# Ternary weights loaded ahead of the last expert group, causal keys in four single units, epsilon inside the aggregation

**Profiler page.** One profiled execution on the slowest core, in us unless ns is written; L12 is line 12 of the kernel. 1 busy time (PEld: TensorE's weight loads), 2 busy tenths in 40 slices (PEclk: granted clock), 3 DMA queues, 4 the chain that ended last, 5 costly groups with the idle time before them and its releaser, 6 DMA issues.

```text
span 163.2 us, 3290 instructions; the slowest of 8 cores (161.4 to 163.2 us)
## 1 busy us (share of the span) xinstructions
PE 152.2 (93%) x1262; PEld 120.7 (74%) x1262; DVE 94.1 (58%) x263; ACT 64.3 (39%) x184; POOL 13.8 (8%) x43
## 2 busy tenths in 40 slices
PE   7997999999999979899999998999999999899993
PEld 6763557999999968587567677987787668678671
DVE  0499972625251357649599644234996541889461
ACT  3346476121001084219794013204981032596120
POOL 2340015000000000120000010010000101210010
PEclk9999999999888999999999999999999999999999
DMA  4899999999999999885000000000000000000000
GB/s 76 241 320 310 324 371 343 322 323 343 353 329 342 292 277 398 272 191 204 0 4 0 0 2 4 0 0 4 0 0 4 0 0 0 6 0 0 4 2 32
DMA packets 6383, 23.24 MB, mean 142 GB/s; under 512 B 712, under 2 KB 2464, under 8 KB 5600
## 3 DMA queue, kind: packets, MB, share of 16 engines
q1 hardware_dynamic: 6368, 23.03, 44.3%
HBM read 22.90 MB, written 0.13 MB: 141 GB/s over the span
## 4 chain that ended last, share of the span: by engine, by line
PE 46%; DMA 29%; DVE 14%; issue 4%; ACT 2%; SPq 2%; POOL 1%; DVEq 0%; POOLq 0%
DMA arena<-in_w 21%; DMA arena<-in_mix 7%; PE PS L1229 5%; PE PS L1085 5%; PE PS L1372 3%; PE PS L1250 3%; DVE arena L749 3%; PE PS L1265 3%; PE PS L1309 2%; PE PS L1298 2%; PE PS L1283 2%; PE PS L1245 2%; PE PS L1035 2%; PE PS L1380 2%; DVE NM L799 2%
## 5 line engine op out<-in xcount | busy, mean ns | idle before, releaser
L1159 PE MATMUL PS<-XT,WE 128*128 128x128 f32 x200 | 25.1, 287 | 0.1
L1159 PEld LDWEIGHTS PS<-XT,WE 128*128 128x128 f32 x200 | 24.7, 202 | 0.5 <-issue 0.2
L1085 PE MATMUL PS<-ones 128*128 128x128 f32 x114 | 19.7, 303 | 1.1 <-DVE absum L682 1.1
L1085 PEld LDWEIGHTS PS<-ones 128*128 128x128 f32 x114 | 16.2, 205 | 4.9 <-issue 3.6
L542 ACT ACTIVATE WE<-PS,NM,RS 128x256 f32<-128x256 f32 x32 | 17.6, 578 | 5.0 <-DVE NM L801 2.7
L1229 PE MATMUL PS<-tables,WE 128*128 128x128 f32 x96 | 13.2, 277 | 1.0 <-ACT WE L542 0.6
L807 DVE TENSOR_REDUCE NM<-PS 128x2 f32<-128x512 f32 x16 | 9.9, 681 | 6.7 <-PE PS L1250 6.7
L1172 PE MATMUL PS<-WE,early 128*128 128x256 f32 x50 | 13.3, 411 | 0.2 <-DVE early L784 0.2
L507 ACT ACTIVATE early<-PS 128x512 f32<-128x512 f32 (+2 forms) x7 | 3.9, 551 | 23.9 <-PE PS L1159 23.9
L771 DVE SCALAR_TENSOR_TENSOR gated<-early,PS 128x512 f32<-128x512 f32 (+2 forms) x7 | 4.4, 629 | 15.3 <-ACT early L507 11.5
L817 DVE COPY WE<-PS 128x512 f32<-128x512 f32 x20 | 12.7, 668 | 0.3 <-PE PS L1229 0.3
(11 more groups left out here) (209 smaller groups left out, 258.3 us busy)
## 6 DMA issues: line engine op xcount, KB each, us to landing
WE<-in_experts SPq DMA_DIRECT2D x5, 1536.0 KB, 29.3
arena<-in_out SPq DMA_DIRECT2D x4, 640.0 KB, 18.5
arena<-in_mix SPq DMA_DIRECT2D x4, 576.0 KB, 10.5
arena<-in_wq SPq DMA_DIRECT2D x4, 512.0 KB, 13.4
arena<-in_w SPq DMA_DIRECT2D x1, 1408.0 KB, 35.0
WE<-in_experts SPq DMA_DIRECT2D x1, 1152.0 KB, 17.6
WE<-in_experts SPq DMA_DIRECT2D x1, 768.0 KB, 37.0
arena<-in_w3T SPq DMA_DIRECT2D x1, 640.0 KB, 32.9
```

Of the source, the lines that this page charges most:

```text
L1085: mm(PS[:, bank, 0:P], ones[:, :], ones[:, :], start=True, stop=True)
L1159: last = mm(PS[:, bank, f * P:(f + 1) * P], w[:, c, f * P:(f + 1) * P], XT[:, c, :], start=c == 0, stop=c == 1)
```

**Starting point.**

| what | value |
|---|---|
| time, median of 3 (lowest to highest) | 166.34 us (165.86 to 166.74) |
| the profiled execution: its time / span of its slowest core | 165.36 us / 163.2 us |
| spans of the eight cores | 161.4 to 163.2 us |
| TensorE matmul / VectorE / ScalarE / GpSimd busy | 93% / 58% / 39% / 8% of the span |
| transfers, mean over the span | 142 GB/s, 23.24 MB |
| transfers from 46 to 54 us / granted TensorE clock there | 334 GB/s / 0.81 |
| last expert group / w12 | 768 KB / 1408 KB |

**Task.**

```python
def _layernorm(x, axis=-1, eps=1e-05):
    m = jnp.mean(x, axis=axis, keepdims=True)
    v = jnp.var(x, axis=axis, keepdims=True)
    return (x - m) / jnp.sqrt(v + eps)

# ternary MLP: each weight matrix is scaled by the mean of its absolute values
def _quantize(w):
    gamma = jnp.mean(jnp.abs(w))
    return jnp.clip(jnp.round(w / (gamma + EPS)), -1.0, 1.0)
x1 = x @ _quantize(w1).T
x2 = x @ _quantize(w2).T
out = (jax.nn.sigmoid(x1) * x2) @ _quantize(w3).T

# causal attention: the keys depend on the context alone, not on x
kv = latent_kv @ Wkv_expand.T
k, v = jnp.split(kv, 2, axis=-1)
...
x = x + jnp.tanh(g_xattn[0]) * _L0_xattn_ref(ctx, _layernorm(x), ...)
x = x + jnp.tanh(g_ffn[0]) * _L0_ffn_ref(_layernorm(x), ...)        # 16 experts + shared
x = x + jnp.tanh(g_xattn[1]) * _L1_xattn_ref(_layernorm(x), ctx, ...)   # latent
x = x + jnp.tanh(g_ffn[1]) * _L1_ffn_ref(_layernorm(x), ...)        # ternary
x = x + jnp.tanh(g_xattn[2]) * _L2_xattn_ref(_layernorm(x), ctx, ctx, ...)   # shared (grouped)
x = x + jnp.tanh(g_ffn[2]) * _L2_ffn_ref(_layernorm(x), ...)        # LoRA mixture
x = x + jnp.tanh(g_xattn[3]) * _L3_xattn_ref(_layernorm(x), ctx, ...)   # causal
x = x + jnp.tanh(g_ffn[3]) * _L3_ffn_ref(_layernorm(x), ...)        # adapter mixture
```

**Modification.** w12 is issued ahead of the last expert group. The causal keys, two fills of two matmuls each, become four units: the first fill moves to bank 4 and to the latent turn (one unit ahead of it, one in place of two matmuls on ones), the second fill is begun after the ternary turn and ended in the slot of the old one, ahead of the shared turn. ScalarE copies the first fill out ahead of the latent attention. The aggregation reads a third triple of constants (0, 0, D * 1e-5) beside the two of the statistics, so that its variance contains epsilon; GpSimd's add is gone.

```diff
-    order += [(1, ("fold", "out", 0)), (5, ("abs", 1)), (7, ("latent", "turn", 0)), (6, ("latent", "q", 0)),
+    order += [(1, ("fold", "out", 0)), (5, ("abs", 1)), (4, ("k3", 0)), (7, ("latent", "turn", 0)), (6, ("latent", "q", 0)),
               (7, ("latent", "q", 1))]
...
-    order += [(0, ("centred", "wq", 0)), (1, ("centred", "ra", 0)), (2, ("k3", 0)), (7, ("ternary", "turn", 0))]
+    order += [(0, ("centred", "wq", 0)), (1, ("centred", "ra", 0)), (7, ("ternary", "turn", 0)), (6, ("k3", 1))]
...
-    order += [(0, ("centred", "wb", 0)), (6, ("k3", 1)), (7, ("shared", "turn", 0))]
+    order += [(0, ("centred", "wb", 0)), (7, ("shared", "turn", 0))]
...
-        BN, MV, RS = sb("BN", [P, 6]), sb("MV", [P, 2]), sb("RS", [P, 1])
-        eps, neg_half = sb("eps", [P, 1]), sb("neg_half", [P, 1])
+        BN, MV, RS = sb("BN", [P, 9]), sb("MV", [P, 2]), sb("RS", [P, 1])
+        neg_half = sb("neg_half", [P, 1])
...
-            for g in range(NG):
+            for g in range(NG - 1):
                 experts(g)
             wait_filled(sp, "fold", "mixed", 3)
             sp.wait_ge(pool_pads, 2)
             full = H1 // P
             sp.dma_start(w12[:, :, 0:H1], a["w12"]).then_inc(mlp_loaded, 16)
+            experts(NG - 1)
...
             def rstd(n):
 
                 pool.wait_ge(mv_ready, n + 1)
-                link(pool.tensor_tensor(RS[:, :], MV[:, 1:2], eps[:, :], ALU.add))
-                pool.tensor_tensor(RS[:, :], RS[:, :], neg_half[:, :], ALU.pow).then_inc(rstd_ready, 1)
+                pool.tensor_tensor(RS[:, :], MV[:, 1:2], neg_half[:, :], ALU.pow).then_inc(rstd_ready, 1)
...
             query_out(0)
             query_out(1)
+            causal_keys_out(0)
             attention("latent")
...
             turn_out("ternary")
-            causal_keys_out(0)
...
-                link(dve.bn_stats(BN[:, :], X[:, :]))
+                link(dve.bn_stats(BN[:, 0:6], X[:, :]))
                 carry_wait()
                 dve.bn_aggr(MV[:, :], BN[:, :]).then_inc(mv_ready, 1)
...
-            for dst, value in ((ones[:, :], 1.0), (SC[:, :], LOW), (LG[:, :], LOW), (absum[:, :], 0.0)):
+            for dst, value in ((ones[:, :], 1.0), (SC[:, :], LOW), (LG[:, :], LOW), (absum[:, :], 0.0),
+                               (BN[:, 6:8], 0.0), (BN[:, 8:9], D * 1e-5)):
                 last = dve.memset(dst, value)
...
+            def causal_keys(k, c):
+
+                if c == 0:
+                    pe.wait_ge(kv3_loaded, 32)
+                    begin("k3", k)
+                bank, _ = FILLS["k3", k]
+                last = mm(PS[:, bank, c * S:(c + 1) * S], wk_3[:, (2 * k + c) * P:(2 * k + c + 1) * P], ctxT[:, :],
+                          start=True, stop=True)
+                if c == 1:
+                    end(last, "k3", k)
...
+            causal_keys(0, 0)
             turn("latent")
-            keep_busy(2, 4)
+            causal_keys(0, 1)
             wait_drained(pe, "latent", "turn", 0)
...
             centred("ra", ra_2)
-            causal_keys(0)
             turn("ternary")
+            causal_keys(1, 0)
             pe.wait_ge(signs_ready, 4)
...
             centred("wb", wb_2)
-            causal_keys(1)
+            causal_keys(1, 1)
             norms[0] += 1
             pe.wait_ge(xn_ready, norms[0])
             bank = begin("shared", "turn", 0)
```

More of the change, by code:

```diff
@@ L343, in _ @@
         def _(pool):
[L344 to L350, removed]
             def rstd(n):
                 pool.wait_ge(mv_ready, n + 1)
-                link(pool.tensor_tensor(RS[:, :], MV[:, 1:2], eps[:, :], ALU.add))
-                pool.tensor_tensor(RS[:, :], RS[:, :], neg_half[:, :], ALU.pow).then_inc(rstd_ready, 1)
-            pool.memset(eps[:, :], 1e-5)
+                pool.tensor_tensor(RS[:, :], MV[:, 1:2], neg_half[:, :], ALU.pow).then_inc(rstd_ready, 1)
             pool.memset(neg_half[:, :], -0.5)
@@ L364, in _ @@
             pool.tensor_tensor(r1[:, :, :], ctxN[:, :, :], ropeN[:, :, 0, :], ALU.mult)
-            link(pool.tensor_tensor(r2[:, :, :], ctxNs[:, :, :], ropeN[:, :, 1, :], ALU.mult))
+            pool.tensor_tensor(r2[:, :, :], ctxNs[:, :, :], ropeN[:, :, 1, :], ALU.mult).then_inc(p_step, 1)
+            pool.wait_ge(p_step, 1)
             pool.tensor_tensor(VV[:, :, :], r1[:, :, :], r2[:, :, :], ALU.add).then_inc(kv_ready, 1)
```

**After the run.** Change in run time: -1.3%.

The kernel with the change takes 163.91 us (median of 9 runs, 163.3 to 164.89), the kernel before 166.12 us beside it (10 runs); the ratio is 0.9871, with a 95% interval of 0.9842 to 0.9899. In the profiled executions the slowest core went from 163.2 to 161.7 us. Medians here are over all executions of a kernel; the ratios and their intervals leave out slow ones, in which a die of four cores ran at a lower clock or the whole was clearly longer.

A forecast was written before the change was run, and what follows sets the result against it. TensorE was taken as the limit up to about 60 us, with VectorE's waits for GpSimd on the path in later norms. Gains 0.5 + 0.54 + 0.1 - 0.1, about 1.1 us, gave 165.2 us, range 164.2 to 166.4.

The forecast's parts named there:

- the causal keys come off slots where their 1.13 us were mostly hidden: Ahead of the ternary and shared turns: TensorE waits there anyway, so moving the keys makes room for norms, brings little alone.
- The GpSimd step, 0.27 us ahead of each of two layers: Norms ahead of ternary layer and shared attention: dropping GpSimd's epsilon instruction and hand-over saves 0.27 us each, 0.54 together.
- The cost in the latent attention, 0.1 us: Latent stage: two half units of some 0.55 us replace a wait and two fillers, which may cost 0.1 us.
- The expert layer's norm, 0.1 us: Expert layer's norm: filler hides part of the saving from epsilon inside the aggregation; perhaps 0.1 us stays.
- The order of loads, 0.5 us, on late cores only: End of expert groups: ternary weights land 2.3 us earlier, ScalarE's tanh limits the gain to about 0.5 us, late cores only.
- The way to the other side: Slowest core not waiting for weights, norms hidden, half units delaying latent turn and queries 0.2 us each: 166.8 us.

**Why the prediction was wrong.**

The direction was right and the size was not: 1.1 us was forecast (its terms add up to 1.04), 165.2 us with a range of 164.2 to 166.4, and 2.2 us came, 163.91 us. Of the difference 0.8 us is the causal keys, which the forecast put at nothing; some 0.2 us each come from the latent attention and, by subtraction, from the load order.

**The main cause.** The causal keys were on the path. Ahead of the ternary layer's turn TensorE ran two key matmuls (1.13 us by the trace, from 98.18 us) although the normalised rows were ready at 98.31; the turn came at 99.24. With the keys moved and nothing else, the ternary layer went from 12.64 to 11.84 us; with epsilon moved and nothing else, it stayed at 12.64; with both it took 11.58. So 0.80 us of that layer's 1.06 us is the keys' own, and the remaining 0.26 us is the GpSimd step (the addition of epsilon), which counts only once the keys are gone.

**The step that failed: "the causal keys come off slots where their 1.13 us were mostly hidden".** The prediction took it that behind the ternary turn TensorE waits for the signs, and the trace of before does name the sign instruction as what ended TensorE's wait ahead of the up products. But the program makes the up products wait for the signs of w12 only, and the instruction in the chain makes those of w3: after the change the up products started at 98.94 us and it ended at 99.47. What they wait for is XT, the transposed rows, and behind that the turn. The rows that show it were in the trace of before: XN done at 98.31 us, the key matmuls from 98.18, the turn at 99.24, XT done at 100.09, the sign instruction already at 99.90, the up products from 100.19.

**The GpSimd step, 0.27 us ahead of each of two layers.** The size was right (1.06 us less 0.80 us in the ternary layer, and 0.26 us ahead of the shared attention), the condition was not. Epsilon alone shortened neither layer (12.64 and 19.40 us), and the keys alone did not shorten the shared attention (19.39 us). Ahead of the ternary turn the key matmuls held TensorE for longer than the norm; ahead of the shared turn the two chains ended nearly together, so that neither part brought anything there without the other.

**The cost in the latent attention, 0.1 us.** It was twice that: with the keys alone this stage took 29.24 instead of 29.02 us, since the turn started 0.13 us and the queries 0.21 us later. But with the new epsilon alone it took 28.71 us, because a gap of 0.34 to 0.36 us on VectorE ahead of a copy near its end is not there in the kernels with the new epsilon. Together the stage became 0.11 us shorter instead of 0.1 us longer. That the gap goes with the new epsilon is shown; why it goes is open.

**The expert layer's norm, 0.1 us.** The end of that layer differs by nearly 2 us between cores and does not show it, but its start does: the first up product comes 4.25 us behind the residual add ahead of it instead of 4.31. So it was 0.06 us, and the fillers did hide most.

**The order of loads, 0.5 us, on late cores only.** The mechanism held in the runs compared: before, two of the eight cores waited 0.59 and 0.84 us for the weights, and after, none; the weights landed at 54.4 us instead of 56.4 (medians of the cores). The size is known by subtraction alone: 2.2 us less the 1.43 us of the later layers leaves 0.8 us for the order and the norm, with the interval of the ratio 0.2 to 1.2; between the slowest cores of the two profiles the layer's end moved by 0.2 us. What the prediction left out is that the wait depends on TensorE's clock, not only on the transfer. In runs where the clock stayed at 1.00 from 46 to 54 us instead of 0.81, the new order of loads alone took the kernel from 165.76 to 163.37 us, 2.4 us, and the whole change took it from 165.21 to 161.28. With the old order the weights landed at 55.6 to 58.1 us on the cores at the one clock and at 55.7 to 58.5 at the other; TensorE was there earlier. And behind the longer wait the granted clock fell to 0.50 on some cores, the slowest among them, which then took 6.4 to 6.5 us instead of 5.3 from the absolute sums to the end of the last group; with the new order none of 16 cores did. What decides which core falls is open.

**The way to the other side** (weights that are not waited for, norms hidden by fillers, half units that delay the latent turn, 166.8 us) did not come: only its last part is seen, the turn's 0.13 us and the queries' 0.21 us.

**What to carry to other kernels.**

Filler work that is put in a wait is hidden only as long as the wait lasts: compare its end with the time at which the data of the next instruction is ready, and where the chain of waits names a releaser, look in the program whether that instruction is waited for at all. Where two chains end nearly together, as the norm and the keys ahead of the shared attention, either saving alone measures nothing and both together pay, so savings that measured nothing alone should be tried in pairs. A transfer that lands just in time at a reduced clock is late at the full one: price the order of loads at the fastest clock seen, since otherwise the clock's gain is lost in the wait. And look at the granted clock behind a wait as well as at its length: here the slowest cores lost 1.2 us after it.

**What the runs showed of the hardware.**

- The granted TensorE clock of the same program differs between groups of runs: from 46 to 54 us it was 0.88 on the slowest core in one profile of the whole change and 1.00 in another, with TensorE busy throughout in both (the two may come from different chips). In the first profile of the kernel before it was 0.81 of the full 2.4 GHz on the slowest core. The Trainium skill, "TensorE: Matmul & The Clock Gate", section "Seeing it yourself", tells of a peak-current limit that takes a whole die to 13/16 of its clock; 0.81 agrees with that ratio, and no run here shows what set it off or why it stayed away in the later runs.
- Behind a wait of TensorE the granted clock can fall to 0.50, its lower level: with the old order of loads, at a clock of 1.00 until then, seven of 32 traced cores show it after waits of 1.70 to 3.15 us, and the work up to the end of the last expert group took 6.43 to 6.47 us instead of 5.28. With the new order, without the wait for the weights, none of 16 cores does.
- A matmul rate that follows the clock and a transfer rate that does not: 50 records and 334 GB/s from 46 to 54 us at 0.81, 60 records and 332 GB/s at 1.00.
- Three constants more in the aggregation's input cost it 0.01 us (0.19 us for nine numbers, 0.18 for six), while the GpSimd add that they replace took 0.19 us and its hand-over 0.08.
